# Cross-attention: scores and query projection in plain fp32 in place of high and low parts

**Profile.** One profiled execution on the slowest core, in us unless ns is written; L12 is line 12 of the kernel. 1 busy time (PEld: TensorE's weight loads), 2 busy tenths in 40 slices (PEclk: granted clock), 3 DMA queues, 4 the chain that ended last, 5 costly groups with the idle time before them and its releaser, 6 DMA issues.

```text
span 201.6 us, 2729 instructions
## 1 busy us (share of the span) xinstructions
PE 167.5 (83%) x876; PEld 107.9 (54%) x876; DVE 150.0 (74%) x223; ACT 123.5 (61%) x196; POOL 88.2 (44%) x87
## 2 busy tenths in 40 slices
PE   0894949969989797999899969998999879979700
PEld 0683726534656563666566636665665446529600
DVE  1489998996486889758898999687764294348984
ACT  4187276797875478368856796668565855571160
POOL 8329900000002800061088708920790557399692
PEclk9998797999999999999999999999999999999965
DMA  6997002406007302510215120422120320302214
GB/s 223 338 301 284 0 0 76 161 0 215 27 26 222 105 3 87 192 70 6 67 47 193 48 86 28 154 65 78 32 107 15 104 104 13 100 6 107 104 54 156
DMA packets 9471, 20.18 MB, mean 100 GB/s; under 512 B 2928, under 2 KB 3056, under 8 KB 9456
## 3 DMA queue, kind: packets, MB, share of 16 engines
q1 hardware_dynamic: 9456, 20.00, 29.7%
HBM read 15.34 MB, written 4.42 MB: 98 GB/s over the span
## 4 chain that ended last, share of the span: by engine, by line
PE 47%; DVE 28%; DMA 8%; issue 7%; SPq 4%; ACT 3%; POOL 1%; DVEq 0%; ACTq 0%; POOLq 0%
PE ps_o L478 10%; PE ps_c L452 10%; DVE nmax L704 10%; DVE q_low L695 6%; PE ps_max L402 5%; PE ps_s L433 4%; PE ps_q L379 4%; PE ps_s L439 4%; PE ps_s L435 4%; DVE keys_mask L713 4%; DMA xt_sb<-xT 3%; DMA rec<-rec_dram 3%; DMA den_t<-den_sb 2%; SPq L277 2%; PE ps_q L417 2%
## 5 line engine op out<-in xcount | busy, mean ns | idle before, releaser
L584 ACT ACTIVATE probs<-ps_s 128x512 f32<-128x512 f32 x48 | 28.4, 591 | 22.2 <-PE ps_s L439 21.7
L704 DVE TENSOR_REDUCE nmax<-ps_max 128x16 f32<-128x1024 f32 x30 | 36.5, 1218 | 5.3 <-PE ps_max L402 4.8
L457 PE MATMUL ps_d<-probs,con 128*32 128x512 f32 x96 | 34.0, 605 | 0.0
L452 PE MATMUL ps_c<-probs,v_bd 128*32 128x512 f32 x96 | 34.0, 605 | 0.0
L899 POOL TENSOR_TENSOR y<-y,brow 128x512 f32<-128x512 f32 x13 | 18.3, 1407 | 33.7 <-ACT y L615 33.7
L478 PE MATMUL ps_o<-wo_sb,cn 128*128 128x256 f32 x112 | 27.5, 389 | 2.4 <-DVE res L769 1.3
L433 PE MATMUL ps_s<-q_high,keys_mask 128*128 128x512 f32 x64 | 28.5, 445 | 1.1 <-DVE q_low L695 1.1
L553 ACT ACTIVATE q_high<-ps_q,bcol 64x512 fp32r<-64x512 f32 x28 | 19.1, 682 | 14.5 <-PE ps_q L379 14.2
L478 PEld LDWEIGHTS ps_o<-wo_sb,cn 128*128 128x128 f32 x112 | 20.3, 190 | 14.0 <-issue 9.5
L875 POOL TENSOR_TENSOR keys_low<-k_l,con 128x512 fp32r<-128x512 f32 x8 | 9.0, 1151 | 39.3 <-PE ps_s L439 39.2
L402 PEld LDWEIGHTS ps_max<-keys_mask,q_high 128*128 128x128 f32 x120 | 16.9, 190 | 16.6 <-issue 11.7
(11 more groups left out here) (93 smaller groups left out, 302.7 us busy)
## 6 DMA issues: line engine op xcount, KB each, us to landing
xt_sb<-xT SPq DMA_DIRECT2D x8, 512.0 KB, 4.6
x_sb<-x SPq DMA_DIRECT2D x8, 512.0 KB, 4.9
rec<-rec_dram SPq DMA_DIRECT2D x14, 256.0 KB
out<-y SPq DMA_DIRECT2D x6, 512.0 KB, 2.7
m_sb<-maskT SPq DMA_DIRECT2D x8, 128.0 KB, 4.7
ctx_t<-ctxT SPq DMA_DIRECT2D x1, 512.0 KB, 5.1
brow<-bias_rows SPq DMA_DIRECT2D x1, 512.0 KB, 7.6
out<-y SPq DMA_DIRECT2D x2, 256.0 KB, 2.0
```

What stands on the lines that cost most here:

```text
L452: pe.matmul(ps_c[32 * quad:32 * quad + 32, 0], v_bd[:, b, p], probs_of(k), start=True, stop=True)
L457: pe.matmul(ps_d[other:other + 32, 0], con[:, ONES + 32 * j:ONES + 32 * j + 32], probs_of(k), start=j == 0, stop=j == 1, skip_group_check= ...
L584: act.activation(probs_of(k), ps_s[:, k % 2], ACT.Exp).then_inc(e_done, 1)
L704: dve.tensor_reduce(nmax[:, c % 2, t], max_bank(c, t)[:].rearrange("p a (h k) -> p (a h) k", k=KEYS), AX_X, ALU.max, negate=True).then_inc ...
```

**Old kernel.**

- time, median of 2 runs: 205.75 us (202.53 to 208.98)
- the profiled execution, its span: 203.5 us, 201.6 us
- busy: TensorE, VectorE, ScalarE, GpSimd: 167.5, 150.0, 123.5, 88.2 us
- busy between 80 and 100 us: TensorE, VectorE, ScalarE: 19.02, 15.71, 12.59 of 20 us
- first matmul of the scores, first chunk: at 28.77 us
- maxima (L704), 30 reductions of 128 x 1024: 36.5 us, 1218 ns each
- low queries (L695), 28 of 64 x 512: 21.0 us, 749 ns each
- store of half a chunk, issue to landing: 2.0 us

**Task.**

```python
Q = _split_heads(jnp.einsum('bsd,ed->bse', query, w_q) + b_q)
K = _split_heads(jnp.einsum('bsd,ed->bse', key, w_k) + b_k)
V = _split_heads(jnp.einsum('bsd,ed->bse', value, w_v) + b_v)
scores = jnp.einsum('bhqd,bhkd->bhqk', Q, K) / jnp.sqrt(jnp.float32(D_K))
scores = jnp.where(mask[:, None, :, :] == 0, jnp.float32(-1000000000.0), scores)
attn = jax.nn.softmax(scores, axis=-1)
ctx = jnp.einsum('bhqk,bhkd->bhqd', attn, V)
ctx = ctx.transpose(0, 2, 1, 3).reshape(B, SQ, D_MODEL)
out = jnp.einsum('bsd,ed->bse', ctx, w_o) + b_o + residual
mu = jnp.mean(out, axis=-1, keepdims=True)
var = jnp.mean(jnp.square(out - mu), axis=-1, keepdims=True)
out = (out - mu) * jax.lax.rsqrt(var + LN_EPS) * ln_gamma + ln_beta
```

**Patch.** The fp32r splits of x, of its weights, of the queries and of the keys go. The queries are projected by two plain fp32 matmuls for each half of the features. The scores of one half (8 heads) are four plain fp32 matmuls, each on 32 rows of the array (two heads, k_pair) and into a bank of its own; the mask and the negated maximum are added by fp32r matmuls on 64 and on 4 rows. The first pass reads q_mask, which transfers put together from the mask and the queries, and has one PSUM bank instead of two; its maxima are taken in half tiles. The mask is made by GpSimd, which also makes the key blocks. The order of a step is written out anew on every engine.

```diff
             def load_xt(c):
                 if c >= 2:
-                    sp.wait_ge(xl_done, c - 1)
-                    sp.wait_ge(xh_done, c - 1)
+                    sp.wait_ge(q_done, 2 * (c - 1))
                 sp.dma_start(xt_sb[:, c % 2], xT[c]).then_inc(in_xt[c % 2], 16)
+            def copy_queries(c, j):
+                sp.wait_ge(qe_done, 2 * c + j + 1)
+                if c >= 2:
+                    sp.wait_ge(max_done, HALVES * (c - 1))
+                for half in range(2):
+                    sp.dma_start(q_mask[rows(half), c % 2, half, j].bitcast(F32), q_sb[rows(half), c % NQ, j]
+                                 ).then_inc(qm_in[c % 2], 16)
...
+            for s in range(CHUNKS):
+                if s + 4 < CHUNKS:
+                    load_xt(s + 4)
+                if s + 3 < CHUNKS:
+                    load_mask(s + 3)
+                if s >= 3:
+                    load_x(s)
+                if s + 2 < CHUNKS:
+                    copy_mask(s + 2)
+                    copy_queries(s + 2, 0)
+                if s >= 1:
+                    spread_denominators(s - 1)
+                    broadcast_reciprocals(s - 1)
+                if s + 2 < CHUNKS:
+                    copy_queries(s + 2, 1)
+                if s >= 3:
+                    store(s - 3)
...
-                for w, a in ((wq_h, xt_h), (wq_l, xt_h), (wq_h, xt_l)):
...
+                for d in range(PC):
+                    mm = pe.matmul(query_bank(c, j), wq_sb[:, d, j * P:(j + 1) * P], xt_sb[:, c % 2, d],
+                                   start=d == 0, stop=d == PC - 1)
...
+            def max_scores(c, i):
+                t, j = divmod(i, 2)
+                if i == 0:
+                    queries_ready(c)
+                    pe.wait_ge(neg_done, c)
+                else:
+                    pe.wait_ge(nm_done, HALVES * c + i)
                 for half in range(2):
+                    mm = pe.matmul(ps_w[:, 1, half * 256:half * 256 + 256],
+                                   q_mask[:, c % 2, half, j, t * P:(t + 1) * P],
+                                   k_half[:, (c // PER_BATCH) % 2, half, j].rearrange("p h k -> p (h k)"),
+                                   start=True, stop=True)
...
+            def scores(c, j):
...
+                for quad in range(QUADS):
+                    r = quad_rows(quad)
+                    pe.matmul(ps_s[:, quad], k_pair[r, b, j].rearrange("p h k -> p (h k)"), q_sb[r, c % NQ, j],
+                              start=True, stop=False)
+                pe.wait_ge(mask_done, c + 1)
+                for quad in range(QUADS):
+                    r = rows(quad % 2)
+                    pe.matmul(ps_s[:, quad], both_id[r].rearrange("p h k -> p (h k)"), mask[r, c % NQ],
+                              start=False, stop=False)
+                pe.wait_ge(neg_done, c + 1)
+                for quad in range(QUADS):
+                    r = slice(32 * quad, 32 * quad + 4)
+                    pe.matmul(ps_s[:, quad], select[r, j], neg[r, c % 2], start=False, stop=True).then_inc(s_done, 1)
...
+            # TensorE, step s; front is s + 1, ahead s + 2, behind s - 2
+                scores(s, 0)
+                    max_scores(front, 0)
+                    project_queries(ahead, 0)
+                    max_scores(front, 1)
+                    values(s - 1, 1)
+                    max_scores(front, 2)
+                    output(behind, 0, 0)
+                    output(behind, 0, 1)
+                    max_scores(front, 3)
+                scores(s, 1)
+                    max_scores(front, 4)
+                    project_queries(ahead, 1)
+                    max_scores(front, 5)
+                values(s, 0)
+                    max_scores(front, 6)
+                    output(behind, 1, 0)
+                    max_scores(front, 7)
+                    output(behind, 1, 1)
+                    turn_max(front)
...
+            # VectorE, step s, second part
+                    maxima(front, 4)
+                    reciprocals(s - 1)
+                    maxima(front, 5)
+                    maxima(front, 6)
+                    maxima(front, 7)
+                    residual(behind, 1)
+                    moments(behind, 1)
```

More of the change, by code:

```diff
@@ L49 @@
 PAIRS = HEADS // 2
+QUADS = 4
 PC = D // P
@@ L107, in build @@
         wo_sb = sb("wo_sb", [P, PC, D])
-        wq_h = sb("wq_h", [P, PC, D], F32R)
-        wq_l = sb("wq_l", [P, PC, D], F32R)
+        both_id = sb("both_id", [P, 2, KEYS], F32R)
+        select = sb("select", [P, 2, P], F32R)
         kt = sb("kt", [P, 2, BATCHES, KEYS])
[L111 to L116, removed]
+        k_pair = sb("k_pair", [P, BATCHES, 2, 2, KEYS])
+        k_half = sb("k_half", [P, 2, 2, 2, 4, KEYS], F32R)
         v_bd = sb("v_bd", [P, BATCHES, PAIRS, 32])
         xt_sb = sb("xt_sb", [P, 2, PC, CHUNK])
[L119 to L125, removed]
+        m_sb = sb("m_sb", [P, 2, CHUNK], I32)
+        mask = sb("mask", [P, NQ, CHUNK], F32R)
+        q_sb = sb("q_sb", [P, NQ, 2, CHUNK])
+        q_mask = sb("q_mask", [P, 2, 2, 2, CHUNK], F32R)
+        nmax = sb("nmax", [P, 2, TILES, P])
+        neg = sb("neg", [P, 2, CHUNK], F32R)
+        probs = sb("probs", [P, 2, QUADS, CHUNK])
         cx = sb("cx", [P, 2, 2, CHUNK])
@@ L186, in build @@
+        res_done, bn_done, mv_done = sem("res_done"), sem("bn_done"), sem("mv_done")
+        rep_done = [sem(f"rep_done{j}") for j in range(2)]
+        fill_done, khalf_done, mask_done, xb_done = (sem(n) for n in (
+            "fill_done", "khalf_done", "mask_done", "xb_done"))
+        ln_done, gam_done, bet_done = sem("ln_done"), sem("gam_done"), sem("bet_done")
+        qm_in = [sem(f"qm_in{i}") for i in range(2)]
         den_in = [sem(f"den_in{i}") for i in range(2)]
@@ L244, in max_tiles, with new_batch @@
[L244 to L249, removed]
+        def new_batch(step):
+            return step // 2 + 1 if step % 2 == 0 and step // 2 + 1 < BATCHES else None
         block = ctx.enter_context(nc.Block())
@@ L263, in load_mask, with copy_mask @@
                 if c >= 2:
-                    sp.wait_ge(mask_done, 2 * (c - 1))
-                sp.dma_start(m_sb[:, c % 2], maskT[c]).then_inc(in_mask[c % 2], 16)
+                    sp.wait_ge(mask_done, c - 1)
+                for half in range(2):
+                    sp.dma_start(m_sb[rows(half), c % 2], maskT[c]).then_inc(in_mask[c % 2], 16)
             def load_x(c):
                 if c >= 3:
-                    sp.wait_ge(xb_done, c - 2)
+                    sp.wait_ge(res_done, 2 * (c - 2))
                 sp.dma_start(x_sb[:, c % 3], x[c]).then_inc(in_x[c % 3], 16)
+            def copy_mask(c):
+                sp.wait_ge(mask_done, c + 1)
+                if c >= 2:
+                    sp.wait_ge(max_done, HALVES * (c - 1))
+                for half in range(2):
+                    other = rows(1 - half)
+                    sp.dma_start(q_mask[other, c % 2, half].bitcast(F32),
+                                 mask[other, c % NQ].bitcast(F32).unsqueeze(1).to_broadcast([64, 2, CHUNK])
+                                 ).then_inc(qm_in[c % 2], 16)
+            def copy_queries(c, j):
+                sp.wait_ge(qe_done, 2 * c + j + 1)
+                if c >= 2:
+                    sp.wait_ge(max_done, HALVES * (c - 1))
+                for half in range(2):
+                    sp.dma_start(q_mask[rows(half), c % 2, half, j].bitcast(F32), q_sb[rows(half), c % NQ, j]
+                                 ).then_inc(qm_in[c % 2], 16)
             def spread_denominators(c):
@@ L275, in spread_denominators @@
                     sp.wait_ge(rec_done, c - 1)
[L276 to L279, removed]
+                for quad in range(QUADS):
+                    sp.dma_start(den_t[quad_rows(quad), c % 2],
+                                 den_sb[32 * quad:32 * quad + 4, c % 2].rearrange("r (b n) -> r b n", b=QB)
                                  ).then_inc(den_in[c % 2], 16)
@@ L316, in _ @@
             load_mask(1)
+            copy_mask(0)
+            copy_queries(0, 0)
+            copy_queries(0, 1)
             load_xt(2)
+            copy_mask(1)
             load_mask(2)
+            copy_queries(1, 0)
+            copy_queries(1, 1)
+            load_xt(3)
             load_x(0)
+            load_x(1)
             sp.dma_start(wo_sb[:], wo).then_inc(in_wo, 16)
[L321 to L336, removed]
+            load_x(2)
+            for s in range(CHUNKS):
[15 more added lines that the diff above has]
+                    store(s - 3)
+            store(LAST - 2)
+            for c, i in ((LAST - 1, 1), (LAST, 0), (LAST - 1, 0), (LAST, 1)):
                 store_half(c, i)
-            for c in (CHUNKS - 2, CHUNKS - 1):
+            for c in (LAST - 1, LAST):
                 sp.wait_ge(stored[c % 2], 16 * (c // 2 + 2))
@@ L362, in project_queries @@
             def project_queries(c, j):
[L363 to L367, removed]
```

(248 more changed lines are left out.)

554 lines of the change are left out of this document (167 added, 387 removed).

**Predicted.** TensorE was taken to set the pace mid-kernel, VectorE close behind. From 203.5 us: -8 TensorE, -10 off it, -4 first scores, +15 standing load, +1 tail, giving 197 us, range 185 to 212.

**After the run.** Run time went up by 23.1%.

The changed kernel takes 252.55 us (median of 11 runs, 249.29 to 259.43), the kernel before 206.29 us in the same measurement: 1.231 times as long, 95% interval 1.221 to 1.241. Some runs of every kernel here were disturbed and a few per cent longer; the ratios leave them out, the medians do not.

What follows compares the result with a forecast made beforehand.

Steps and rivals of the forecast that it cites:

- the standing load: SyncE's queue: load of x waits for the second projection, denominators behind it; about 5 us in three steps, +15 us.
- 22 us of gains: Whole kernel: -8 us on TensorE, -10 us off TensorE from splits that go, -4 us at the first scores.
- Off TensorE, -10 us from waits that go: Chain that ended last: low queries, low x and key blocks go; half of some 20 us comes back, -10 us.
- -4 at the start: First scores: free of the splits, they should start some 4 us earlier.
- TensorE's work, -1 us a chunk: Scores fall from 5.5 to 4.0 us a chunk, projection rises from 2.8 to 3.3; about -1 us, -8 in all.
- row groups overlap in plain fp32: Scores on TensorE: if row groups overlap as column groups do, four plain matmuls take 1.0 us, half a chunk 2.0.
- The strongest way to the other side: Scores: row groups do not overlap, sixteen half chunks take 5.1 us, not 2.0; +50, about 247 us; slower overall 0.23.

**Why the prediction was wrong.**

The prediction was 197 us, from 203.5; 252.6 were measured. The main cause: on SyncE's queue, which issues in program order, the load of x four chunks ahead waits for the step's second projection, and the denominators, the reciprocals and the copies of the queries wait behind it. With that one load moved to the end of its step, and nothing else, the kernel went from 252.6 to 226.9 us, and TensorE's waits for maxima from 32.3 to 4.7 us. With the load last, the copies of the queries on ScalarE's queue and the denominators issued ahead of the copy of the mask, the one undisturbed run of four took 208.7 us. One queue thus accounts for some 44 of the 49 us lost, the last 18 of them by that one run.

Two steps of the prediction failed. It priced the standing load at 15 us, and moving it gave back 25.7; the copies of the queries on the same queue were put at nothing, and parting them too gave back another 18. And it counted on 22 us of gains (8 on TensorE, 10 off it, 4 at the start): without its term for the load it would have said 182.5 us, but no kernel measured came below the one before, not even with the queues parted (208.7 us).

- **The mechanism of the loss was forecast, its size was not.** The prediction put the standing load at 5 us in three of the steps, 15 in all. Those three steps became 39.3 us longer (14.8, 12.8, 11.7). Four parts were mis-sized or left out. Eleven issues took 8.0 us, 0.73 us each, not the 0.47 of one row, so the reciprocal began 9.4 us after the load, and not 7.5; the reciprocal and the reduction behind it, 1.15 us, were left out of the sum; TensorE was idle for 8.45 to 9.94 us, not 5. The same late queue held the second copy of the queries, for which the next step's first half tile waited another 1.5 and 2.1 us after two of the three. And behind the first long wait TensorE's granted clock was 0.52 for 12 us, so that the four score matmuls took 2.0 us in place of 1.07.
- **The two chains on one queue were not seen as a ring.** In steps 4 to 6, where no such load is issued, a step was still 1.5 to 3.3 us longer than before: denominators, reciprocal, DRAM, reciprocals back, copy of the queries, 5 to 6 us from its issue to its landing, first half tile. Putting the copy ahead of the reciprocals, with the load last, only made the division wait instead (224.2 us).
- **Off TensorE, -10 us from waits that go, and -4 at the start: neither came.** The -10 was half of what the making of the low queries (q_low) and the key blocks (keys_mask) had on the chain that ended last, some 20 us. But a share of that chain is not time that TensorE waited. In the kernel before, TensorE waited for the two only 4.0 us in the whole execution. VectorE's busy time did fall, from 150.0 to 96.5 us, but TensorE then waited for VectorE because VectorE waited for a transfer. The first scores came 1.0 us earlier, not 4. The two waits of the kernel before, in us, times, longest:

```profile
PE ps_max L402 <- DVE keys_mask L713: 2.9, 1, 2.9
...
PE ps_s L433 <- DVE q_low L695: 1.1, 1, 1.1
```

- **TensorE's work, -1 us a chunk: about half of it, and hidden.** Half a chunk of scores took 2.17 us (2.0 forecast) and half a projection 1.72 us on the chain (1.64 forecast), so the two took 7.8 us a chunk in place of the 8.3 that the prediction worked out for the kernel before, half a us less. With the queues parted, step 4 was 18.4 us long, all of it busy, against 20.7 before.
- **That row groups overlap in plain fp32 was right.** Four matmuls of 512 columns on four row groups took 1.07 us. One on all the rows takes 0.86, half of the 1.72 us that two such matmuls of the projection take in the same kernel, so four of them 3.44: a gain of 3.2 times. The Trainium skill, TensorE: Matmul & The Clock Gate, section Measured speedup vs the span model, gives 3.07 times for four row tiles of 32 rows and 512 columns; the trace agrees within 5%.
- **The strongest way to the other side named the wrong cause.** Row groups that do not overlap were priced at 247 us, which is near the 252.6 measured, but the trace rules it out. A time that fits is no evidence for its story.

What stays open: the last 5 us of the 208.7 us kernel against the one before. It was profiled in an execution of 215.45 us, 12.1 us of span above the one before, and 5.7 of these are in step 0, its start-up (23.0 us against 17.3). TensorE does the same work in step 0 in all five kernels with the change (some 76 matmul records). With the load of x first, the step took 19.9 us in both kernels, at a mean granted clock of 0.83; with the load last, 23.0 to 24.0 us in all three, at 0.67 to 0.70. So part of what moving the load gave back seems to be lost again there; that is one execution of each kernel, and why the clock was lower was not tried.

**What to carry to other kernels.**

List every queue's issues in program order with the wait that stands ahead of each, and ask of each wait what it holds up behind it: a prefetch that waits for a buffer to come free belongs at the end of its step, behind the transfers that somebody is waiting for. Two chains that feed each other are better not put on one queue: here each order of the two made one of them late. Do not book a share of the chain that ended last as a gain; book what the engine that sets the pace waited for. And when a wait of a few us is found by reading, price it over the whole ring back to itself, with the clock that TensorE has after an idle stretch, not only by the work that it delays at first.

**What the runs showed of the hardware.**

An issue on SyncE's queue took 0.34 us for the load of x, and 0.57 to 1.0 us for masks, copies and denominators; eleven of them were 8.0 us.

Issuing the copies of the queries from ScalarE's queue, and the denominators ahead of the copy of the mask, with the same bytes moved (29.73 MB in both), took the kernel from 222.4 to 225.4 us in three undisturbed runs to 208.7 in one. The Trainium skill, DMA: Bandwidth & Descriptors, section Issuing engines are not separate DMA queues, says that issuing from several engines saves only the time of issuing, which is usually small beside the transfer. The measurement differs in what counts here: a second issuing engine also keeps a transfer from standing behind another one's wait.
